# VectorE forms silu(up) times gate straight from the gate projection's PSUM bank, tile by tile

## The diff under test

VectorE no longer multiplies two SBUF operands of 1024 columns once a pair. It issues two instructions of 512 columns, each of which reads the gate's PSUM bank, adds the bias (a column of 128 values) and multiplies by the silu tile. ScalarE's gate eviction and the SBUF buffer `gate` are gone. The semaphore `gate_kept`, which gives gate banks back to TensorE, is now raised by VectorE's instructions, and it also takes the place of `pair_made` for the spill and for ScalarE's silu buffers.

```diff
             def spill_chunk(n):
                 for j in range(KT // 2):
-                    sp.wait_ge(pair_made, n * (KT // 2) + (j + 3))
+                    sp.wait_ge(gate_kept, n * KT + (2 * j + 2 + RING))
...
             def factors(q):
-                act.wait_ge(pair_made, q + 1)
+                if q >= 2:
+                    act.wait_ge(gate_kept, 2 * (q - 1) + RING)
                 for i in (2 * q, 2 * q + 1):
                     k = i % KT
                     act.wait_ge(up_mm, i + 1)
                     nc.scalar.activation(silu[:, q % 2, i % 2], bank[k % 2][:, :], ACT.Silu,
                                          bias=cols_sb[:, V_UP + k:V_UP + k + 1]).then_inc(silu_ready, 1)
-                    act.wait_ge(gate_mm, i + 1)
-                    nc.scalar.activation(gate[:, q % 2, i % 2], bank[2 + k % RING][:, :], ACT.Identity,
-                                         bias=cols_sb[:, V_GATE + k:V_GATE + k + 1]).then_inc(gate_kept, 1)
...
-            act.wait_ge(gate_mm, NCH * KT)
+            act.wait_ge(gate_kept, NCH * KT + RING)
...
             def product(q):
                 dve.wait_ge(silu_ready, 2 * q + 4)
-                dve.wait_ge(gate_kept, 2 * q + 2 + RING)
                 dve.wait_ge(put_off[q % RING], 16 * (q // RING + 1))
-                v.tensor_tensor(held[:, q % RING], silu[:, q % 2], gate[:, q % 2], ALU.mult).then_inc(pair_made, 1)
+                for i in (2 * q, 2 * q + 1):
+                    k = i % KT
+                    dve.wait_ge(gate_mm, i + 1)
+                    v.scalar_tensor_tensor(out=held[:, q % RING, i % 2], in0=bank[2 + k % RING][:, :],
+                                                 scalar=cols_sb[:, V_GATE + k:V_GATE + k + 1],
+                                                 in1=silu[:, q % 2, i % 2], op0=ALU.add,
+                                                 op1=ALU.mult).then_inc(gate_kept, 1)
```

More of the change, by code:

```diff
@@ L239, in build @@
         wdown_sb = put(s, "wdown_sb", [P, KT, D])
-        gate = put(s, "gate", [P, 2, 2, CH])
         bdown_sb = sb("bdown_sb", [E, D])
@@ L350, in build @@
         gate_kept = sem("gate_kept")
-        pair_made = sem("pair_made")
         put_off = [sem(f"put_off{i}") for i in range(RING)]
@@ L609, in _ @@
             act.sem_inc(silu_ready, 2)
-            act.sem_inc(gate_kept, RING)
             def factors(q):
-                act.wait_ge(pair_made, q + 1)
+                if q >= 2:
+                    act.wait_ge(gate_kept, 2 * (q - 1) + RING)
                 for i in (2 * q, 2 * q + 1):
@@ L683, in _ @@
             dve.sem_inc(res_ready, 2 * TPC)
-            dve.sem_inc(pair_made, 2)
+            dve.sem_inc(gate_kept, RING)
             def ln_stats(a):
```

## What the kernel has to compute

```python
def _L0_ffn_ref(x, Wr, br, Wup, bup, Wgate, bgate, Wdown, bdown):
    router_scores = jax.nn.softmax(xt @ Wr + br, axis=-1)        # 4096 tokens x 64 experts
    fs = _grouped_routing_scores(router_scores)                  # sorts each expert's scores
    up = jnp.einsum('td,edh->teh', xt, Wup) + bup
    gate = jnp.einsum('td,edh->teh', xt, Wgate) + bgate
    h = jax.nn.silu(up) * gate * fs[:, :, None]
    out = jnp.einsum('teh,ehd->td', h, Wdown) + fs @ bdown
...
h = _layernorm(x, axis=-1) * (1 + cb) + sb
x = x + gb * _L0_ffn_ref(h, ...)
```

## Baseline

| | before |
|---|---|
| time, median of 3 executions (lowest to highest) | 572.48 us (571.9 to 572.86) |
| span of the profiled execution | 568.9 us |
| PE busy | 460.3 us (81%) |
| VectorE (DVE) busy | 469.4 us (83%) |
| ScalarE (ACT) busy | 258.1 us (45%) |
| silu evictions L618 on ACT | x128, 89.6 us |
| gate evictions L621 on ACT | x128, 89.8 us |
| products L901 on DVE | x64, 79.6 us |

### Its profile

The page is one execution under the profiler, slowest core; times in us unless marked ns, Lnnn a source line. Parts: engine busy times, 40 slices in busy tenths (PEclk is TensorE's granted clock), DMA queues, the critical chain, the costliest instruction groups (busy, mean ns, idle before and its releaser), DMA issues.

```text
span 568.9 us, 5941 instructions
## 1 busy us (share of the span) xinstructions
PE 460.3 (81%) x1576; PEld 281.6 (49%) x1576; DVE 469.4 (83%) x766; ACT 258.1 (45%) x520; POOL 53.1 (9%) x30
## 2 busy tenths in 40 slices
PE   3998915999774999999999998201957999999996
PEld 3444503845453777776766666101841344444442
DVE  5986386269649999999999999999999687778773
ACT  3014412323766999898888888213852000000000
POOL 1273000000009400000000000000007100000000
PEclk9999975699966899999999999755987899999999
DMA  8900000000008244443434343640333488888951
GB/s 265 388 6 29 1 1 0 1 0 2 0 7 215 111 165 168 185 184 147 184 161 172 156 175 148 233 175 0 140 155 111 147 296 293 295 286 290 299 161 37
DMA packets 29608, 82.34 MB, mean 145 GB/s; under 512 B 2899, under 2 KB 11667, under 8 KB 28820
## 3 DMA queue, kind: packets, MB, share of 16 engines
q1 hardware_dynamic: 25074, 79.60, 38.6%
q10 hardware_dynamic: 4514, 2.51, 1.5%
HBM read 44.36 MB, written 35.65 MB: 141 GB/s over the span
## 4 chain that ended last, share of the span: by engine, by line
PE 42%; DVE 34%; ACT 13%; issue 9%; DMA 1%; ACTq 0%; DVEq 0%
PE bank L1263 19%; DVE keys L914 8%; DVE held L901 6%; ACT silu L618 6%; DVE keys L913 6%; PE bank L1151 5%; PE bank L1051 4%; ACT gate L621 4%; PE bank L1074 2%; PE bank L1129 2%; ACT keys L633 2%; DVE gated L979 2%; DMA wmod_sb<-in_wmod 1%; PE bank L1179 1%; PE bank L1116 1%
## 5 line engine op out<-in xcount | busy, mean ns | idle before, releaser
L1263 PE MATMUL bank<-hid,wdown_sb 128*128 128x512 f32 x256 | 120.2, 619 | 8.3 <-DVE hid L1000 8.3
L1000 DVE TENSOR_TENSOR hid<-back,gated 128x512 f32<-128x512 f32 x128 | 92.1, 731 | 22.2 <-PE bank L1263 21.4
L1213 PE MATMUL bank<-h2hi,wup_hi 128*128 (+1 forms) x128 | 57.0, 445 | 55.0 <-ACT silu L618 52.1
L618 ACT ACTIVATE silu<-bank,cols_sb 128x512 f32<-128x512 f32 x128 | 89.6, 700 | 22.7 <-DVE held L901 19.3
L621 ACT ACTIVATE gate<-bank,cols_sb 128x512 f32<-128x512 f32 x128 | 89.8, 702 | 1.1 <-PE bank L1215 1.1
L1263 PEld LDWEIGHTS bank<-hid,wdown_sb 128*128 128x128 f32 x256 | 47.8, 195 | 70.5 <-issue 51.1
L901 DVE TENSOR_TENSOR held<-silu,gate 128x1024 f32<-128x1024 f32 x64 | 79.6, 1243 | 0.0
L913 DVE TENSOR_TENSOR keys<-keys 128x512 f32<-128x512 f32 (+9 forms) x66 | 77.2, 1170 | 0.5 <-DVE keys L871 0.2
L914 DVE TENSOR_TENSOR keys<-keys 128x512 f32<-128x512 f32 (+9 forms) x66 | 77.3, 1171 | 0.0
L1213 PEld LDWEIGHTS bank<-h2hi,wup_hi 128*128 128x128 f32 x128 | 24.7, 193 | 76.3 <-ACT silu L618 66.6
L665 ACT ACTIVATE outt<-bank,gb 128x512 f32<-128x512 f32 x8 | 5.5, 687 | 117.5 <-PE bank L1263 117.5
(11 more groups left out here) (176 smaller groups left out, 587.9 us busy)
## 6 DMA issues: line engine op xcount, KB each, us to landing
spill<-held SPq DMA_DIRECT2D x64, 512.0 KB, 2.6
back<-spill SPq DMA_DIRECT2D x64, 512.0 KB, 4.6
x_sb<-in_x SPq DMA_DIRECT2D x8, 256.0 KB, 6.8
tabf_sb<-in_tabf SPq DMA_DIRECT2D x4, 512.0 KB, 8.7
tabi_sb<-in_tabi SPq DMA_DIRECT2D x1, 2048.0 KB, 10.4
gated<-probt SPq DMA_DIRECT2D x4, 512.0 KB, 8.8
out_y<-res ACTq DMA_DIRECT2D x8, 256.0 KB, 4.8
w_raw<-in_wup SPq DMA_DIRECT2D x1, 1024.0 KB, 11.5
```

Source lines behind the costliest of these rows:

```text
L618: nc.scalar.activation(silu[:, q % 2, i % 2], bank[k % 2][:, :], ACT.Silu, bias=cols_sb[:, V_UP + k:V_UP + k + 1]).then_inc(silu_ready, 1)
L1000: v.tensor_tensor(hid[:, k % RING], back[:, k // 2, k % 2], gated[:, bass.ds(n * (2 * CH) + s * CH, CH)], ALU.mult).then_inc(hid_ready, 1)
L1213: mm(out_, w_hi, m_hi, start=alone, stop=False)
L1263: mm(bank[4 + s][:, :], wdown_sb[:, k], hid[:, k % RING], start=(k == 0), stop=(k == KT - 1)).then_inc(down_mm, 1)
```

## Expected

The prediction took VectorE to bound the kernel where the change acts: 0.18 us more for each of 64 pairs, 11.5 us, gave 584.0 us. With at most a few us of stalls, it forecast 584.5 us, range 578 to 592.

## Measured

New time over old: 1.0237, so slower.

The kernel takes 584.96 us after the change (median of 4 executions, 583.91 to 589.58) and 572.25 us before (median of 4). The ratio is 1.0237, with a 95% interval from 1.0194 to 1.028: slower by about 12.7 us. The profiled execution took 583.93 us and has a span of 582.1 us, 13.2 us more than the span before.

What follows compares the result with a forecast made beforehand.

Steps and rivals of the forecast that it cites:

- VectorE bounds the stretch: From 187 to 363 us VectorE is busy 176.00 of 176.00 us, ScalarE 150.99, TensorE 162.88; products had no idle time before them.
- ScalarE's freed time buys nothing: Removing 128 gate evictions from ScalarE was not expected to save time, as ScalarE was not the limit there.
- The price of the new instruction: In the products: 0.66 us per 512-column instruction with a column scalar, 1.32 us for two; a PSUM operand seems free.
- the 0.18 us as one term: Each pair's product takes up 1.32 us of VectorE instead of 1.14; over 64 pairs, 11.5 us more.
- Less lead for TensorE, up to a few us: TensorE runs at most two pairs ahead of VectorE instead of about three; few stalls, at most a few us extra.
- The strongest way to the other side: ScalarE's evictions paced the steps through tied waits; 0.70 us freed per eviction, about 568 us; chance of faster 0.04.
- the sum's 584.0 us: The 11.5 us that 64 pairs add on VectorE give a kernel time of 584.0 us, before any stalls.
- A slip that changed nothing: Side case for the new instruction: at the plain multiply's 0.61 us each, the kernel would take 577 us.

## Afterwards

### Why the prediction was right

The main cause: while the scores are sorted and the threshold is searched, VectorE has no free time, and the change puts more on it. A pair's product took up 1.14 us as one instruction of 1024 columns and takes up 1.32 us as two of 512, each with a column of scalars. Over 64 pairs that is 64 x 0.18 = 11.5 us. The two pieces of the trace that hold the products grew by 9.78 us (the sort) and 1.44 us (the eight threshold rounds), 11.2 us together. The median rose by 12.7 us in the first comparison and by 11.4 us (583.16 against 571.75) in a second.

- **VectorE bounds the stretch.** The prediction read this from the sort of the kernel before, where VectorE was busy for 176.00 of 176.00 us. It held: 183.97 of 184.00 us after the change, and no idle time before any product.
- **ScalarE's freed time buys nothing.** It held to within 1 us. ScalarE's busy time fell by 64.4 us. With the evictions put back (as copies) and the three-operand product reading SBUF, the kernel took 583.86 us, beside 583.16 for the change on the same chip, and the sort was 0.76 us longer than in the change.
- **The price of the new instruction.** The prediction took 0.66 us from another three-operand instruction with a column of scalars, and added that a PSUM operand seems to cost nothing. Both held: 1.32 us a pair from PSUM and from SBUF alike with the bias column, 1.20 us from both with a plain multiply.
- **What the price is made of.** The prediction took the 0.18 us as one term, and three runs split it. The second instruction is 0.06 us: two plain multiplies from SBUF took up 1.20 us, and the kernel 577.46 against 571.75. The columns of scalars are 0.06 us each, so 0.12: with a constant in their place, and so without the bias, the pair took up 1.20 us and the kernel took 574.79 against 571.79. The 0.06 us does not grow with the width, as a single three-operand instruction of 1024 columns with such a column took up 1.20 us against 1.14 for the plain one.
- **Less lead for TensorE, up to a few us.** The prediction expected that TensorE, whose gate banks now come free only with the product, would run less far ahead and stall little. Its matmuls waited 17.5 us for products, where they had waited 9.3 us in the sort for ScalarE's silu before. That did not lengthen the kernel: with a plain multiply reading the same banks, freed in the same way, the kernel took 575.16 us, 3.4 us over before, and its two instructions a pair alone ask for 64 x 0.06 = 3.8 us. The few us that the prediction allowed for this were not needed.
- **The strongest way to the other side** was that ScalarE's evictions secretly paced the sorting steps, so that without them the kernel would take about 568 us, a figure for which the prediction gave no sum. It fell: without the gate evictions and with a plain multiply the kernel still took 575.16 us against 571.75.
- **What the sum did not have.** Two things of unlike sign. In the sort, the products took up 10.22 us more, and the steps between them 0.44 us less, for a reason that was not followed. And in the profiled execution 2.16 us lie ahead of the first product; 1.60 of them are where the granted clock fell to a mean of 0.66 from 50 to 55 us. Of eight profiles of kernels that share this code, four had the dip, and one run of the unaltered change did not, with TensorE as idle just ahead of it. So the sum's 584.0 us, and the 584.5 us that was forecast from it, came as close to the measured 584.96 partly by chance. The first comparison's median is also 1.0 us above its own profiled execution (583.93), and no trace shows why. Why the clock dips in some executions stays open.
- **A slip that changed nothing.** For two instructions at the plain multiply's 0.61 us the prediction gave 577 us; its own numbers give 577.6. The plain multiply itself measured 0.60 us in these runs.

The Trainium skill, in "Vector Engine (DVE) Microarchitecture Reference", section "Measured stream behaviour on trn2", puts a one- or two-source VectorE operation at 1.0417 ns a column plus about 75 ns an instruction once the queue overlaps them; by that, one multiply of 1024 columns takes up an estimated 1.14 us and two of 512 an estimated 1.22 us. The traces agree within 0.02 us: 1.14 and 1.20 us. The Trainium skill's page "VectorE: DVE Perf Modes", in the section on the TRN2 errata, lists a fixed 58 cycles for a source in SBUF and 120 for one in PSUM; at 0.96 GHz that would be an estimated 0.065 us more for each instruction from PSUM, 8.3 us for 128 of them. The traces do not agree for what an instruction takes up of a full VectorE, which was 0.60 us from either place, and the measurement decides.

### What to carry to other kernels

Before an operation is fused into the consumer, read which engine is full in that stretch: work moved onto a full VectorE cost nearly all of its extra occupancy here (11.2 us of a reckoned 11.5), while the engine that is relieved only waits longer. Price a VectorE instruction by the distance between starts in a gapless stretch, not by its recorded duration, and count the instructions: here each one more cost 0.06 us, and each column of scalars another 0.06 us. A bias that can be added where an engine has slack should stay there.

### What the runs showed of the hardware

- A column of scalars costs a VectorE instruction about 0.06 us of occupancy, at 512 columns and at 1024; a constant in its place costs nothing that shows (0.60 us for 512 columns, as the plain multiply).
- A PSUM operand costs a VectorE multiply of 512 columns nothing in a full queue: 0.60 us from either memory.
- The recorded duration of the same instruction differed between two executions of the same kernel (means of 733 and 797 ns) while the distance from a pair's start to the next instruction's stayed at 1.32 us.
- The granted clock fell to a mean of 0.66 to 0.71 over the 5 us from 50 to 55 in four of the eight profiled executions, in code that all share. The stretch around it, from one VectorE instruction to another, took 24.90 to 24.96 us with the dip and 23.30 or 23.31 without.
